# A gated cross-attention block with routed experts: another order of slots and of the layer norm's first steps, and narrow weights with their two parts side by side

## The diff under test

The slots at the end are taken in another order: seven plain ones first, then a mixed one at every third place, two plain ones last (before: a mixed one first, 14 plain, three mixed, one plain). The first slot's product waits for the folded weights in parts, its low part's products last, and its sum on VectorE stands ahead of one more split. In the first layer norm, the five steps that turn a set's variances into scale and shift run one after another instead of with other work between them, ScalarE normalises the first tiles ahead of the second set's root, the filling transposes go from 36 to 24, and the first score products stand in another order, the first of them at half width. In the softmax's last round the order of VectorE's work differs. The gate's and the bias's weights hold their high and low parts side by side: a tile's logits take 4 products instead of 6 and one VectorE addition more, the bias takes 8 products instead of 12, and its spreading takes 5 transfers instead of 3. The third transposition of a step comes one context tile later.

```diff
...
         eb = sb("eb", [P, KH, NE], F32)
-        eb_hi = sb("eb_hi", [P, KH, NE], F16)
-        eb_lo = sb("eb_lo", [P, KH, NE], F16)
-        ob = sb("ob", [NE, O], F32)
+        eb_hl = sb("eb_hl", [P, KH, 2 * NE], F16)
+        ob = sb("ob", [2 * NE, O], F32)
         gw = sb("gw", [P, KD, NE], F32)
-        gw_hi = sb("gw_hi", [P, KD, NE], F16)
-        gw_lo = sb("gw_lo", [P, KD, NE], F16)
+        gw_hl = sb("gw_hl", [P, KD, 2 * NE], F16)
+        lg_part = sb("lg_part", [P, NE], F32)
         gb = sb("gb", [P, NE], F32)
...
-        turns = [0] + list(range(NP, NSL - 1)) + list(range(1, NP)) + [NSL - 1]
+        turns = list(range(NP, NSL))
+        for g in range(NP):
+            turns.insert(NSL - 3 * (NP - g), g)
...
             sp.dma_start(ctx[0:REST, NF, :], ctx_rest).then_inc(ctx_loaded, 16)
-            sp.dma_start(ob[:, :], out_b.rearrange("(a o) -> a o", a=1).broadcast_to([NE, O])).then_inc(bias_loaded, 16)
+            sp.wait_ge(ob_zeroed, 1)
+            sp.dma_start(ob[0:NE, :], out_b.rearrange("(a o) -> a o", a=1).broadcast_to([NE, O])).then_inc(bias_loaded, 16)
             sp.wait_ge(empty_ready, 2)
...
             sp.wait_ge(c_ready, NT)
-            for h in range(2):
-                sp.dma_start(bias2[h:h + 1, :].rearrange("a (e o) -> a e o", e=NE),
-                             bias_hl[:, h, :]).then_inc(bias_spread, 16)
-            nothing = empty[2:P, 0:D].bitcast(F16)
-            sp.dma_start(bias2[2:P, :].rearrange("p (n c) -> p n c", c=2 * D),
-                         nothing.unsqueeze(1).broadcast_to([P - 2, NE * O // (2 * D), 2 * D])).then_inc(bias_spread, 16)
+            for n in range(4):
+                part, h = n // 2, n % 2
+                sp.dma_start(bias2[n:n + 1, :].rearrange("a (e o) -> a e o", e=NE),
+                             bias_hl[part * NE:(part + 1) * NE, h, :]).then_inc(bias_spread, 16)
+            nothing = empty[4:P, 0:D].bitcast(F16)
+            sp.dma_start(bias2[4:P, :].rearrange("p (n c) -> p n c", c=2 * D),
+                         nothing.unsqueeze(1).broadcast_to([P - 4, NE * O // (2 * D), 2 * D])).then_inc(bias_spread, 16)
...
                                     base=0, pattern=[[-1, P]], channel_multiplier=1).then_inc(ident_ready, 1)
+            nc.gpsimd.memset(ob[:, :], 0.0).then_inc(ob_zeroed, 1)
             nc.gpsimd.memset(empty[:, :], 0.0).then_inc(empty_ready, 1)
...
             pool.wait_ge(small_loaded, 80)
-            split_weight(KH, eb[:, :, :], eb_hi[:, :, :], eb_lo[:, :, :])
-            split_weight(KH + 1, gw[:, :, :], gw_hi[:, :, :], gw_lo[:, :, :])
+            split_weight(KH, eb[:, :, :], eb_hl[:, :, 0:NE], eb_hl[:, :, NE:2 * NE])
+            split_weight(KH + 1, gw[:, :, :], gw_hl[:, :, 0:NE], gw_hl[:, :, NE:2 * NE])
             nc.gpsimd.tensor_scalar(gb[:, :], gb[:, :], W_SCALE, None, ALU.mult).then_inc(w_ready, 1)
...
             root(0)
+            norm_tiles(0)
             root(1)
-            norm_tiles(0)
             group_high(0)
...
             norm_tiles(1)
-            root(2)
             group_high(2)
             group_high(3)
+            root(2)
             norm_tiles(2)
...
-            def scale(g, between):
+            def scale(g):
...
                 nc.vector.reciprocal(rs[:, w], sd[:, w]).then_inc(rs_done, 1)
-                between(0)
                 dve.wait_ge(rs_done, m + 1)
...
                                                op0=ALU.add, op1=ALU.mult).then_inc(rs_done, 1)
-                between(1)
                 dve.wait_ge(rs_done, m + 2)
...
                                                op0=ALU.mult, op1=ALU.mult).then_inc(rs_done, 1)
-                between(2)
                 dve.wait_ge(rs_done, m + 3)
...
                                                op0=ALU.add, op1=ALU.mult).then_inc(rs_done, 1)
-                between(3)
                 dve.wait_ge(rs_done, m + 4)
...
             dve.wait_ge(x_loaded[1], 16)
-            scale(0, lambda n: statistic(XG + n))
+            scale(0)
+            for i in range(XG, 2 * XG):
+                statistic(i)
             aggregate(1)
             dve.wait_ge(x_loaded[2], 16)
-            scale(1, lambda n: statistic(2 * XG + n))
+            statistic(2 * XG)
+            scale(1)
             dve.wait_ge(x_loaded[3], 16)
-            for i in range(3 * XG, NT):
+            for i in range(2 * XG + 1, NT):
                 statistic(i)
...
             group_low(0)
-            scale(2, lambda n: group_low(1) if n == 0 else None)
+            scale(2)
+            group_low(1)
             group_low(2)
...
             dve.wait_ge(gscale_ready, 3)
-            for j in range(1, NS):
-                row_max(j, j % 2, P if j < NF else REST)
+            for j in range(1, NF):
+                row_max(j, j % 2, P)
                 inverse(j - 1, P)
...
                     context_low(j - 2, P)
+            row_max(NF, 0, REST)
+            inverse(NF - 1, P)
+            context_low(NF - 2, P)
+            gated(NF - 1, P)
+            prob_low(NF - 1, P, 1, slice(0, POOL_T))
+            context_low(NF - 1, P)
             inverse(NF, REST)
-            context_low(NF - 1, P)
+            prob_low(NF, REST, 0, slice(0, 2 * P))
             gated(NF, REST)
-            prob_low(NF, REST, 0, slice(0, 2 * P))
             context_low(NF, REST)
...
                 dve.wait_ge(bias_loaded, 16)
-                nc.vector.scalar_tensor_tensor(out=bias_f, in0=ps[0:NE, BIAS_BANK, 0:O], scalar=C_UNSCALE, in1=ob[:, :],
+                nc.vector.scalar_tensor_tensor(out=bias_f, in0=ps[0:2 * NE, BIAS_BANK, 0:O], scalar=C_UNSCALE, in1=ob[:, :],
                                                op0=ALU.mult, op1=ALU.add).then_inc(bias_step, 1)
                 dve.wait_ge(bias_step, 1)
-                nc.vector.tensor_scalar(bias_f, bias_f, gscale[0:NE, 2:3], None, ALU.mult).then_inc(bias_step, 1)
+                nc.vector.tensor_scalar(bias_f, bias_f, gscale[0:2 * NE, 2:3], None, ALU.mult).then_inc(bias_step, 1)
                 dve.wait_ge(bias_step, 2)
...
                 dve.wait_ge(logits_ready, i + 1)
-                nc.vector.tensor_tensor(lg[:, :], logits_ps, gb[:, :], ALU.add).then_inc(lg_done, 1)
+                nc.vector.tensor_tensor(lg_part[:, :], logits_ps[1], gb[:, :], ALU.add).then_inc(lg_half, 1)
                 if last:
                     place_add(i - 1)
+                dve.wait_ge(lg_half, i + 1)
+                nc.vector.tensor_tensor(lg[:, :], logits_ps[0], lg_part[:, :], ALU.add).then_inc(lg_done, 1)
                 dve.wait_ge(lg_done, i + 1)
...
             for n in range(2, NSL):
-                slot_lo(n)
+                if n > 2:
+                    slot_lo(n)
                 slot_sum(n - 2)
+                if n == 2:
+                    slot_lo(n)
                 if n % 2 == 0 and n + 3 < NSL:
...
                 if n >= 4:
-                    pe.wait_ge(tr_lo_done, n - 1 if n < 6 else n - 5)
+                    pe.wait_ge(tr_lo_done, n - 3)
                 g = n // 2
...
+            def first_half(h):
+
+                pe.wait_ge(tr_hi_done, h + 1)
+                pe.wait_ge(cT_ready, 1)
+                w = slice(2 * P * h, 2 * P * (h + 1))
+                for k in range(KD):
+                    for part in (cT_hi, cT_lo):
+                        nc.tensor.matmul(ps[:, 0, w], part[:, 0, k * P:(k + 1) * P], yT_hi[:, k, w],
+                                         start=h == 0 and k == 0 and part is cT_hi, stop=False)
+
...
             pe.wait_ge(x_first, 16)
-            keep_warm(36)
+            keep_warm(24)
             transposes(0)
             transposes(1)
-            first_high(0, 0)
+            first_half(0)
+            first_half(1)
+            first_high(1, 0)
             transposes(2)
             transposes(3)
-            first_high(1, 0)
             first_high(0, 1)
-            first_low(0, 0)
-            first_low(1, 0)
             first_high(1, 1)
...
             transposes(5)
-            first_low(0, 1)
-            first_low(1, 1)
+            first_low(0, 0)
             transposes(6)
             transposes(7)
+            pe.wait_ge(tr_lo_done, 5)
+            first_high(0, 2)
+            first_low(0, 1)
             pe.wait_ge(tr_lo_done, 6)
-            first_high(0, 2)
+            first_high(0, 3)
             first_low(0, 2)
-            first_high(0, 3)
             first_low(0, 3)
+            first_low(1, 0)
+            first_low(1, 1)
             pe.wait_ge(tr_lo_done, NG)
...
                 for c in range(KH):
-                    for part, other in ((eb_hi, ow_hi), (eb_hi, ow_lo), (eb_lo, ow_hi)):
-                        ins = nc.tensor.matmul(ps[0:NE, BIAS_BANK, 0:O], part[:, c, :], other[:, c, :],
-                                               start=m == 0, stop=m == 3 * KH - 1)
+                    for other in (ow_hi, ow_lo):
```

(47 more changed lines are left out.)

## The computation

```python
def _L0_xattn_ref(enc_outputs, dec_outputs):
    a_t = jnp.einsum('bed,btd->bet', enc_outputs, dec_outputs)
    a_t = jax.nn.softmax(a_t, axis=-1)
    c_t = jnp.einsum('bet,bed->btd', a_t, enc_outputs)
    return c_t
...
    logits = xt @ gate_w + gate_b
    idx = jnp.argmax(logits, axis=-1)
    all_out = jnp.einsum('td,edh->teh', xt, expert_w) + expert_b[None]
    onehot = jax.nn.one_hot(idx, expert_w.shape[0], dtype=x.dtype)
    sel = jnp.einsum('te,teh->th', onehot, all_out)
    out = sel @ out_w + out_b
...
x = x + jnp.tanh(g_xattn[0]) * _L0_xattn_ref(ctx_1024, _layernorm(x, axis=-1))
x = x + jnp.tanh(g_ffn[0]) * _L0_ffn_ref(_layernorm(x, axis=-1), ...)
```

## Baseline

| what | value |
|---|---|
| median of three runs | 216.81 us (216.74 to 217.74) |
| the profiled execution, its own time | 216.89 us |
| its span in the profile | 214.8 us |
| busy: TensorE, VectorE, GpSimd, ScalarE | 198.0, 164.4, 141.5, 118.3 us |
| granted TensorE clock over the span | 0.989 |
| chain that ended last: TensorE, VectorE, queue of SyncE | 60%, 20%, 6% |
| TensorE idle ahead of L1149, released by L747 on VectorE | 1.0 us, once |
| GpSimd idle ahead of L488, released by L967 | 14.7 us, twice, longest 14.4 us |

### Its profile

The page is one execution under the profiler, slowest core; times in us unless marked ns, Lnnn a source line. Parts: engine busy times, 40 slices in busy tenths (PEclk is TensorE's granted clock), DMA queues, the critical chain, the costliest instruction groups (busy, mean ns, idle before and its releaser), DMA issues.

```text
span 214.8 us, 4989 instructions
## 1 busy us (share of the span) xinstructions
PE 198.0 (92%) x1526; PEld 141.6 (66%) x1526; DVE 164.4 (77%) x526; ACT 118.3 (55%) x186; POOL 141.5 (66%) x176
## 2 busy tenths in 40 slices
PE   0989999999999999899999999999999999998960
PEld 0946344444444445688888888989999889686730
DVE  0796769999999999876977867767677894787750
ACT  2267797888888888746234243333445334654400
POOL 2478969679977334903968778888778810177773
PEclk9999999999999999999999999999999999999995
DMA  5989999999200600010023132330413213467321
GB/s 156 368 249 342 314 275 261 264 277 224 86 2 0 195 0 0 3 62 0 13 89 125 41 125 48 112 122 25 122 49 97 79 52 101 124 185 204 118 90 50
DMA packets 24700, 27.11 MB, mean 126 GB/s; under 512 B 2644, under 2 KB 23080, under 8 KB 24682
## 3 DMA queue, kind: packets, MB, share of 16 engines
q1 hardware_dynamic: 22730, 22.40, 37.5%
q0 software_dynamic: 1680, 4.22, 5.4%
q10 hardware_dynamic: 272, 0.26, 0.4%
HBM read 12.65 MB, written 13.76 MB: 123 GB/s over the span
## 4 chain that ended last, share of the span: by engine, by line
PE 60%; DVE 20%; SPq 6%; issue 5%; DMA 4%; ACT 3%; POOL 1%; POOLq 1%; DVEq 0%; ACTq 0%
PE ps L1149 23%; PE ps L1048 19%; DVE smax L732 4%; DVE p_lo L752 4%; PE ps L1125 4%; SPq L343 3%; PE ps L1284 3%; PE ps L1081 3%; SPq L344 3%; DMA xr<-in_x_dram 2%; PE ps L1063 2%; DMA p_lo<-sorted_rows 2%; PE ps L1159 2%; PE ps L1035 1%; ACT prob L535 1%
## 5 line engine op out<-in xcount | busy, mean ns | idle before, releaser
L1149 PE MATMUL ps<-cT_hi,p_hi 128*128 128x256 f16 x208 | 56.1, 272 | 1.0 <-DVE cT_lo L747 1.0
L1149 PE MATMUL ps<-cT_hi,p_lo 128*128 128x256 f16 x194 | 52.8, 272 | 0.0
L1149 PE MATMUL ps<-cT_lo,p_hi 128*128 128x256 f16 x194 | 52.8, 272 | 0.0
L392 POOL TENSOR_TENSOR p_lo<-prob,p_hi 128x1024 f16<-128x1024 f32 (+1 forms) x12 | 26.6, 2214 | 17.0 <-ACT p_hi L540 17.0
L467 POOL TENSOR_SCALAR stage<-stage 128x512 f32<-128x512 f32 x16 | 23.9, 1495 | 18.0 <-ACT prob L568 10.2
L488 POOL DMA_INDIRECT out_dram<-p_lo x19 | 18.7, 986 | 19.9 <-DVE p_lo L967 14.7
L535 ACT ACTIVATE prob<-ps,nbias 128x2048 f32<-128x2048 f32 (+1 forms) x13 | 25.6, 1968 | 11.1 <-DVE nbias L735 8.6
L732 DVE TENSOR_REDUCE smax<-ps 128x1 f32<-128x2048 f32 (+1 forms) x12 | 27.4, 2287 | 3.7 <-PE ps L1048 2.2
L752 DVE TENSOR_TENSOR p_lo<-prob,p_hi 128x1024 f16<-128x1024 f32 (+2 forms) x14 | 28.3, 2019 | 1.2 <-ACT p_hi L540 1.2
L540 ACT ACTIVATE p_hi<-prob 128x2048 f16<-128x2048 f32 (+1 forms) x13 | 24.8, 1909 | 0.4
L1048 PE MATMUL ps<-yT_hi,cT_hi 128*128 128x512 f16 (+1 forms) x88 | 22.6, 379 | 0.8 <-ACT prob L535 0.8
(11 more groups left out here) (179 smaller groups left out, 451.3 us busy)
## 6 DMA issues: line engine op xcount, KB each, us to landing
sorted_rows<-empty SPq DMA_DIRECT2D x4, 2201.5 KB, 23.1
stage<-in_L_ffn_expert_w_t_dram SPq DMA_DIRECT2D x8, 512.0 KB, 4.1
p_lo<-sorted_rows SPq DMA_DIRECT2D x19, 129.5 KB, 2.4
xr<-in_x_dram SPq DMA_DIRECT2D x3, 512.0 KB, 6.9
ctx<-in_ctx_dram SPq DMA_DIRECT2D x1, 1536.0 KB
stage<-in_ctx_t_dram SPq DMA_DIRECT2D x1, 768.0 KB, 8.8
stage<-in_ctx_t_dram SPq DMA_DIRECT2D x1, 577.0 KB, 9.7
xr<-in_x_dram SPq DMA_DIRECT2D x2, 256.0 KB, 4.4
```

The source lines that it names most:

```text
L392: nc.gpsimd.tensor_tensor(p_lo[:, bass.ds(j, 1), POOL_T:T].rearrange("p a t -> p (a t)"), prob[:, b, POOL_T:T], p_hi[:, bass.ds(j, 1), POO ...
L1149: ins = nc.tensor.matmul(ps[:, C_BANKS[b], 0:D], left[0:right.shape[0], j, bass.ds(i * P, P)], right, start=j == 0 and m == 0, stop=j == N ...
```

## Timing with the edit

Run time stayed within half a per cent, up by 0.32%.

The changed kernel takes 217.70 us (median of 20 runs, 217.20 to 219.03) against 216.99 us for the kernel before (20 runs, 216.74 to 218.82); the ratio is 1.0032, 95% interval 1.0017 to 1.0048. It is a little slower. The profiled execution took 217.93 us, its span 216.1 us.

A forecast was written before the change was run, and what follows sets the result against it. The prediction saw three stretches with different limits, GpSimd's stores setting the time at the end; gains of 1.0 (slots), 1.2 (softmax's end), 0.6 (first norm) and 0.4 (logits) sum to 3.2 us, from 216.8 to 213.6, range 211.8 to 215.4.

The forecast's parts named there:

- Logits: four products for six gain 0.8 us, the addition gives back half: Token steps: four logit products save 0.07 us in some 12 steps, 0.8; VectorE's added addition returns half early; 0.4 remains.
- a longer logits chain: Logits on VectorE: TensorE waits 0.3 us in all 16 steps; with later statistics, 219.6 us; slower given 0.05.
- Slots: the end moves with the first store alone: Slots at the end: GpSimd's stores set the time if a slot is ready every 1.29 us; first store 1.0 sooner.
- Softmax's end: a wait of 1.0 us goes, 1.2 in all: Softmax's last round: context tile's low part moved ahead frees TensorE's 1.0 us wait; fewer bias products perhaps 0.3; 1.2 counted.
- First norm: 0.6 us at the first exponential: First layer norm: scale steps back to back start first tiles some 1.2 us sooner; later statistics leave 0.6 at first exponential.

## Looking back

### Why the prediction was wrong

The prediction was 213.6 us, 211.8 to 215.4, with four gains: 0.6 us in the first norm, 1.2 at the softmax's end, 0.4 in the token steps, 1.0 at the slots. The kernel became slower, 217.70 against 216.99 us (ratio 1.0032). The main cause is two losses, each of which used up what the change had gained ahead of it. The first is a second VectorE addition for every tile's logits: it moved the addition to `seen` (the count of each expert's tokens, from which TensorE makes the places in the sorted list) under GpSimd's subtraction for the expert weights. The second is mixed slots among plain ones, for which GpSimd's stores had to wait. With six logit products and one addition put back alone the kernel took 216.94 us, with the old order of slots put back alone 217.31, against 217.13 for the kernel before beside both; with the two put back together it took 216.14, against 216.89 for the kernel before beside it. These two do not make up the whole miss. The forecast was 3.2 us less, the measured time is 0.7 more, and with the two parts put back it is 0.75 less; the rest is gains that did not come, above all at the softmax's end and in the first norm, of whose 1.8 us 0.44 had arrived at the first token tile's residual (94.41 for 94.85 us).

- **Logits: four products for six gain 0.8 us, the addition gives back half.** The step that failed is the price of the addition, about 0.4 us; it cost about 1.5 in the first seven steps. Putting back six products and one addition moved the residual of tile 6 by 1.50 us and the end of the token steps by 1.30, so what the products gained after tile 6, the addition there taken off, was only about 0.2 us. The addition itself is short (0.17 us). What it cost was its moment: two additions to `seen`, which TensorE waits for, began 0.05 and 0.13 us after a GpSimd subtraction had begun and lasted 1.12 and 1.04 us instead of 0.16. With one addition less they began 0.15 and 0.03 us ahead of the subtraction and were not held up; other VectorE steps then met it (0.67 us for 0.17, 0.65 for 0.23), as in the kernel before, but TensorE did not stand still for those. With the subtraction replaced by a fill (the low part of the expert weights left out) no addition to `seen` was long, with both logit additions in place, and the kernel took 215.16 us. The prediction did name a longer logits chain as its way to lose, but priced it at 0.3 us in all 16 steps; it was two hits in the first seven. The products' gain was too large as well: the row from which the prediction read 0.20 us for six was one of the long ones, most steps took 0.15 us for six and 0.10 for four, a gain of 0.05 us a step and not 0.07. From tile 6 to tile 15 the nine steps took 40.61 us, in the kernel before 41.10; but with six products put back they took 40.76, so most of that 0.49 us is not the products'.
- **Slots: the end moves with the first store alone.** The rule held only under its own condition, a slot ready every 1.29 us, and the condition was not worked out for the new order: this is the step that failed. A mixed slot and two plain ones took TensorE 4.24 to 4.39 us where three stores take 3.87: the second plain slot takes the mixed slot's PSUM bank (the part of TensorE's output memory in which a slot's products add up) and waits 0.34 to 0.48 us until VectorE has made both its sums. In the old order three mixed slots in a row, 1.73 us each, leave time for those sums, and a long run of plain slots had built a lead. The first store did come sooner, 0.68 us counted from the moment when the slots' rows are known (11.25 instead of 11.93 us) where 1.0 was predicted, but the gaps behind it cost 1.43. A third bank took away these waits and brought 217.08 us; the gap that stayed followed a late load. How much of the loss is banks and how much loads in an ordinary execution is open: all plain slots but one in front left short gaps in one trace (216.96 us) and a median of 217.97.
- **Softmax's end: a wait of 1.0 us goes, 1.2 in all.** The wait for the context tile's low part went, but 0.2 us was gained. The step that failed is that nothing would take the place of this wait. TensorE then waited 0.79 us at 94.97 us, for the first token tile's residual, which on VectorE stands behind the last low part of the probabilities; and that began at 92.47 us, at 92.38 in the kernel before. The new order itself held it back: it puts the gate's scaling of the last context tile later (91.29 for 90.18 us), ScalarE waited 0.61 us for it and VectorE 0.58 us for ScalarE. This is read from the two traces; no run changed this part alone.
- **First norm: 0.6 us at the first exponential.** It was 0.23. The mechanism was right, the first tiles started 1.37 us sooner, but TensorE then waited for VectorE's low parts of the transposed tokens (0.72 and 0.51 us), whose work had not become less, and the row maxima waited for TensorE (1.01 and 0.47 us). The size was wrong. This too is read from the traces alone.

What slots, softmax's end and first norm have in common: each gain was taken from one wait that went, without asking which wait would come next on the engine that set it. At the logits an operation was priced by its own length, without asking what would run beside the steps that it moved.

### What to carry to other kernels

When a wait goes, look for the next thing that the same engine waits for, and count the gain up to that. Before an operation is added to an engine, look at which of that engine's short instructions start within a few tenths of a microsecond of another engine's long ones, and which engine waits for them: here 0.15 us more turned a 0.16 us step that TensorE waits for into one of 1.1 us. In the kernel before, steps that TensorE did not wait for were held up too (0.67 us for 0.17, 0.65 for 0.23), and TensorE went on. A chain of equal stores at the end is paced by the stores only as long as the slowest short run of producers, here one mixed and two plain slots, is not slower than they are; the mean over all slots does not tell that.

### What the runs showed of the hardware

VectorE instructions that read two tensors in SBUF took longer when they started while GpSimd ran a subtraction of two tensors: 1.12 us for 0.16 (`seen`), 1.07 for 0.16 (L863), 1.48 for 0.51 (L752). `seen` and L863 ended 0.02 us behind the subtraction. Beside GpSimd's fill L863 took 0.16. The Trainium skill, page "SBUF — State Buffer", section "Who interferes with whom", says that a VectorE instruction with two SBUF inputs contends with a GpSimd instruction that reads SBUF and not with one that only writes it. The same section of the Trainium skill calls the pair of ports that the two engines share an exclusive lock. This case's traces agree for the subtraction and the fill. For GpSimd's scaling with one input, which reads SBUF too, they agree only in part:

```profile
102.33 1.49 POOL L471 TENSOR_SCALAR stage<-stage 128x512 f32<-128x512 f32 x1
...
103.21 0.23 DVE L814 SCALAR_TENSOR_TENSOR wsel<-lg,lmax,desc 128x8 f32<-128x8 f32 x1
...
129.54 0.57 DVE L821 SCALAR_TENSOR_TENSOR signed<-wsel,wmax,sign 128x8 f32 x1 [0.15 <-DVE wmax L819]
```

L814 reads `lg` and `desc`, both in SBUF, in the midst of the scaling and takes its usual 0.23 us (its 16 lie between 218 and 235 ns). L821 reads `wsel` and `sign`, also in SBUF. Four times it began 0.05 to 0.07 us behind the start of a scaling; it then took 0.55 to 0.57 us instead of 0.23 and ended 0.86 us ahead of the scaling. So VectorE steps were longer near the start of a scaling and not in its midst.

GpSimd's indirect stores of a slot came about every 1.29 us (0.98 busy, 0.30 issue) in every run in which a slot was ready.
